# Two program blocks joined: attention heads and the last part of a two-layer kernel, with four decays computed before the norm

## The edit

The five engine programs of the heads become functions (`attend_sp` and so on, bodies unchanged) that are called at the head of the last block's programs, so there is one block where there were two. Single waits are added, three buffers are laid out in another order, and two decays are issued before the norm's root rather than after the silus.

```diff
-            with nc.Block() as block:
-                @block.sync
-                def _(sp):
+            def attend_sp(sp):
...            # the same for attend_pool, attend_pe, attend_act, attend_dve
+            own = s("own", [P, NB, 2, D])
+            cmps = s("f_cmp", [P, 6 * (FI // 4)], BF16)
+            xbt = s("xbt", [P, RB, TB, D])
             da = s("da", [P, RD, CH, S])
-            xbt = s("xbt", [P, RB, TB, D])
             hs = s("hs", [P, RH, CH, S])
-            own = s("own", [P, NB, 2, D])
             sil = s("sil", [P, 2, HF])
             hid = s("f_hid", [P, 2, FI])
             mag = s("f_mag", [P, FI])
-            cmps = s("f_cmp", [P, 6 * (FI // 4)], BF16)
+            TURNS = TB * NB * H
+            OUTPUTS = NB * H + 2
...
                 def _(sp):
+                    attend_sp(sp)
...
                 def _(pool):
+                    attend_pool(pool)
...
                     def skip(b):
                         pool.wait_ge(norm2.xn, (b + 1) * TB)
+                        pool.wait_ge(s_res, (b + 1) * TB)
...
+                    pool.wait_ge(pt_ps, TURNS)
                     scale_inputs(0)
                     scale_inputs(1)
                     pool.wait_ge(ds_in, 16)
+                    pool.wait_ge(wo_used, OUTPUTS)
                     skip(0)
...
                 def _(pe):
+                    attend_pe(pe)
...
                         pe.wait_ge(s_scan, 2 * p + 2)
+                        if p == 0:
+                            pe.wait_ge(s_res, NT)
...
                 def _(act):
+                    attend_act(act)
...
                     act.wait_ge(a_ready, 1)
+                    act.wait_ge(pt_ps, TURNS)
                     scale_inputs(0)
                     decay(0)
                     scale_inputs(1)
                     decay(1)
+                    act.wait_ge(wo_used, OUTPUTS)
+                    decay(2)
+                    decay(3)
                     norm_root(act, 1, norm2)
                     silu(0, 0)
                     silu(0, 1)
-                    decay(2)
-                    decay(3)
...
                 def _(dve):
+                    attend_dve(dve)
...
+                    dve.wait_ge(s_res, NT)
                     norm_stats(dve, 1, norm2)
                     for p in range(NU):
```

More of the change, by code:

```diff
@@ new lines, in attend_sp, with load_piece, load_o @@
+            def attend_sp(sp):
+                def load_piece(n):
+                    if n < GATED:
+                        sp.dma_start(f_raw[:, :], f_weights[:, n * FP:(n + 1) * FP]).then_inc(f_in, 16)
+                        return
+                    for h in range(2):
+                        for c in range(4):
+                            at = 2 * KD * FI + (4 * h + c) * D
+                            sp.dma_start(f_raw[32 * c:32 * (c + 1), h * D:(h + 1) * D],
+                                         f_rows[:, n - GATED, at:at + D]).then_inc(f_in, 16)
+                f_rows = f_weights.rearrange("(q f) c -> q f c", f=4)
+                def load_o(i, u):
+                    sp.dma_start(wo_raw[:, u, :], wo_v[:, bass.ds(2 * i + u, 1), :]
+                                 .rearrange("p h n -> p (h n)")).then_inc(o_in[u], 16)
+                for u in range(2):
+                    load_o(0, u)
+                load_piece(0)
+                for b in range(NB):
+                    for i in range(0 if b else 1, H // 2):
+                        for u in range(2):
+                            sp.wait_ge(raw_free, b * H + 2 * i + u - 1)
+                            load_q(sp, i, u)
+                            load_o(i, u)
+                        n = i + b * (H // 2)
+                        if n < PIECES:
+                            sp.wait_ge(f_split, n)
+                            load_piece(n)
+                        if n == 1:
+                            sp.dma_start(w_xs[:, :, :], w_x.rearrange("(k p) n -> p k n", p=P))\
+                                .then_inc(wx_in, 16)
+                            sp.dma_start(w_ds[:, :], w_dt).then_inc(wd_in, 16)
+                            sp.dma_start(dskip[:, :, :], d_skip.rearrange("(o a) n -> o a n", o=1)
+                                         .broadcast_to([P, 1, D])).then_inc(ds_in, 16)
+                            sp.dma_start(a_neg[:, :, :], a_log.rearrange("(k p) n -> p k n", p=P))\
+                                .then_inc(al_in, 16)
+                            sp.dma_start(bd[:, :], b_dt).then_inc(al_in, 16)
@@ new lines, in attend_pool, with split_o, fetch, split @@
+            def attend_pool(pool):
+                def split_o(i, u):
+                    pool.wait_ge(o_in[u], 16 * (i + 1))
+                    pool.wait_ge(wo_used, 2 * i + (u + 1))
+                    pool.sem_inc(stand, 1)
+                    split_hi(pool, wo_h[:, u, :], wo_raw[:, u, :]).then_inc(wo_hi, 1)
+                    pool.wait_ge(wo_hi, 2 * i + (u + 1))
+                    pool.tensor_tensor(wo_l[:, u, :], wo_raw[:, u, :],
+                                       wo_h[:, u, :].bitcast(F32), ALU.subtract).then_inc(wo_ready, 1)
+                    pool.wait_ge(wq_ready, 2 * i + (u + 1))
+                    pool.wait_ge(wo_ready, 2 * i + (u + 1))
+                    pool.sem_inc(raw_free, 1)
+                def fetch(j):
+                    for m in range(PICKS):
+                        pool.indirect_dma_start(
+                            y_pick[m][:, j, :], None, y_dram,
+                            bass.IndirectOffsetOnAxis(slot[:, j, m:m + 1], 0)).then_inc(y_in, 16)
+                def split(i, more=True):
+                    if not isinstance(i, int) or i > 0:
+                        split_q(pool, i, 1)
+                    split_o(i, 0)
+                    fetching = isinstance(i, int) and i < FETCH
+                    if fetching:
+                        fetch(2 * i)
+                    if more:
+                        split_q(pool, i + 1, 0)
+                    split_o(i, 1)
+                    if fetching:
+                        fetch(2 * i + 1)
+                    if not isinstance(i, int) or i >= PIECES:
+                        return
+                    if i < GATED:
+                        pool.wait_ge(f_in, 16 * (i + 1))
+                        part = slice((i % 2) * FI // 8, (i % 2 + 1) * FI // 8)
+                        hi, lo = (w[:, i // 2 * FI:(i // 2 + 1) * FI]
+                                  .rearrange("p (f g) -> p f g", f=4)[:, :, part] for w in (fw_h, fw_l))
+                        raw = f_raw[:, :].rearrange("p (g f) -> p f g", f=4)
+                    else:
+                        pool.wait_ge(f_in, 16 * (GATED + 8 * (i - GATED + 1)))
+                        hi, lo = (w[:, i * FP:(i + 1) * FP] for w in (fw_h, fw_l))
+                        raw = f_raw[:, :]
+                    pool.tensor_copy(hi, raw).then_inc(f_hi, 1)
+                    pool.wait_ge(f_hi, i + 1)
+                    pool.tensor_tensor(lo, raw, hi.bitcast(F32), ALU.subtract).then_inc(f_split, 1)
+                n = [0]
+                def then(ins):
+                    n[0] += 1
+                    ins.then_inc(y_sum, 1)
+                    pool.wait_ge(y_sum, n[0])
+                def split_x():
+                    pool.wait_ge(wx_in, 16)
+                    split_hi(pool, w_xh[:, :, :], w_xs[:, :, :]).then_inc(wx_split, 1)
+                    pool.wait_ge(wx_split, 1)
+                    pool.tensor_tensor(w_xl[:, :, :], w_xs[:, :, :], w_xh[:, :, :].bitcast(F32),
+                                       ALU.subtract).then_inc(wx_split, 1)
+                def split_d():
+                    pool.wait_ge(wd_in, 16)
+                    split_hi(pool, w_dh[:, :], w_ds[:, :]).then_inc(wd_split, 1)
+                    pool.wait_ge(wd_split, 1)
+                    pool.tensor_tensor(w_dl[:, :], w_ds[:, :], w_dh[:, :].bitcast(F32),
+                                       ALU.subtract).then_inc(wd_split, 1)
+                FETCH = 4
+                assert NT == 2 * FETCH
+                for u in range(2):
+                    pool.wait_ge(y_out[u], 16 * ((BLOCKS - u) // 2))
+                pool.wait_ge(y_last, 16)
+                for i in range(FETCH):
+                    split(i)
+                for j in range(NT):
+                    split(FETCH + j)
+                    pool.wait_ge(y_in, 16 * NT * PICKS)
+                    for m in range(PICKS):
+                        then(pool.tensor_scalar(y_pick[m][:, j, :], y_pick[m][:, j, :],
+                                                rw[:, j, m:m + 1], 1.0, ALU.mult, ALU.mult))
+                    then(pool.tensor_tensor(y_pick[0][:, j, :], y_pick[0][:, j, :],
+                                            y_pick[1][:, j, :], ALU.add))
+                    then(pool.tensor_tensor(acc[:, j, :], acc[:, j, :], y_pick[0][:, j, :],
+                                            ALU.add))
+                    if j == 1:
+                        split_x()
```

(252 more changed lines are left out.)

370 lines of the change are left out of this document (removed).

## The program it belongs to

```python
xn = layernorm(x)                                  # x: 2 x 512 x 256
x = x + sparse_attention(xn) + experts(xn)         # 16 heads of 128; the last product adds o @ wo
xn = layernorm(x)                                  # the second norm
# state space layer: for each of 16 states n and each of 2 sequences b
dA = exp(dt[..., None] * A)                        # "decay"
h  = dA * h + (dt * x)[..., None] * B              # scan over 512 steps
y  = einsum('bdn,bn->bd', h, C);  y = y + xn * D_skip
# sparse feed-forward: 2 of every 4 hidden values are kept
hid = silu(xn @ w_gate) * (xn @ w_up)
x = x + y + keep_2_of_4(hid) @ w_down
```

## Where the time went without the edit

| | |
|---|---|
| profiled execution | 748.98 us, span 747.4 us, mean granted clock 0.972 |
| heads' last step, 556 to 566.5 us (10.50 us) | PE 9.23, DVE 5.03, ACT 2.30, POOL 0.24 us busy |
| start of the last block, 566.5 to 580 (13.50 us) | PE 9.54, DVE 12.60, ACT 13.41, POOL 9.23 us busy |
| 580 to 600 (20.00 us) | PE 18.26, DVE 17.38, ACT 13.72, POOL 12.55 us busy |
| 650 to 700 (50.00 us) | PE 46.55, DVE 49.49, ACT 40.86, POOL 36.14 us busy |

### Profiler output for the unedited kernel

The page is one execution under the profiler, slowest core; times in us unless marked ns, Lnnn a source line. Parts: engine busy times, 40 slices in busy tenths (PEclk is TensorE's granted clock), DMA queues, the critical chain, the costliest instruction groups (busy, mean ns, idle before and its releaser), DMA issues. The chain is left out here.

```text
span 747.4 us, 13606 instructions
## 1 busy us (share of the span) xinstructions
PE 680.8 (91%) x3862; PEld 558.2 (75%) x3863; DVE 588.1 (79%) x1417; ACT 429.1 (57%) x963; POOL 321.4 (43%) x496
## 2 busy tenths in 40 slices
PE   5899999699999997999999989999897987999886
PEld 4788888366666655888888868888785776787775
DVE  5389998655555547888888889988787988999996
ACT  3376666422223224665665666667657688989772
POOL 5211174300001106476566654532215655667665
PEclk9999999899999999999999999999999898999989
DMA  7353463011111103222111111110000000000000
GB/s 254 109 188 107 148 234 130 22 37 49 43 43 42 50 22 110 70 72 84 56 43 42 57 48 39 43 30 29 29 2 0 1 1 1 0 2 22 7 2 29
DMA packets 34981, 42.94 MB, mean 57 GB/s; under 512 B 4720, under 2 KB 31152, under 8 KB 33904
## 3 DMA queue, kind: packets, MB, share of 16 engines
q1 hardware_dynamic: 32336, 35.21, 14.6%
q0 software_dynamic: 2592, 7.08, 2.8%
HBM read 33.10 MB, written 9.18 MB: 57 GB/s over the span
## 5 line engine op out<-in xcount | busy, mean ns | idle before, releaser
L1460 ACT ACTIVATE sc<-sc,nmax 128x128 f32<-128x128 f32 (+3 forms) x128 | 71.5, 559 | 57.6 <-DVE nmax L1527 57.6
L809 PE MATMUL ps<-ew,xT 128*128 x184 | 84.6, 603 | 0.7 <-ACT xT L842 0.4
L2041 DVE TENSOR_TENSOR_SCAN hs<-da,ps 128x512 f32<-128x512 f32 x64 | 74.3, 1199 | 0.5 <-PE ps L1830 0.4
L1386 PE MATMUL ps<-ident,sc 128*128 128x128 f32 x320 | 58.2, 280 | 10.5 <-DVE sc L1536 10.0
L1536 DVE TENSOR_SCALAR sc<-sc,rrec 128x128 f32<-128x128 f32 (+3 forms) x128 | 64.2, 502 | 4.5
L773 POOL DMA_DIRECT2D y_scratch<-e_y x22 | 12.0, 548 | 123.5 <-DVE e_y L872 123.5
L1453 ACT ACTIVATE pT_h<-ps 128x128 fp32r<-128x128 f32 (+3 forms) x128 | 55.2, 431 | 16.3 <-PE ps L1386 13.5
L1541 DVE TENSOR_TENSOR pT_l<-ps,pT_h 128x128 fp32r<-128x128 f32 (+3 forms) x128 | 61.6, 484 | 3.2 <-ACT pT_h L1453 0.9
L591 DVE SCALAR_TENSOR_TENSOR index<-irelu,small,index 128x128 f32<-128x128 f32 (+3 forms) x128 | 63.4, 553 | 0.8 <-ACT irelu L567 0.2
L1527 DVE CUSTOM_DVE_ANT_0 sc<-ps,index 128x128 f32<-128x128 f32 (+3 forms) x128 | 60.8, 482 | 3.5 <-PE ps L59 1.0
L64 POOL TENSOR_SCALAR wq_h<-wq_raw 128x256 fp32r<-128x256 f32 x48 | 20.2, 420 | 98.2 <-PE ps L59 60.3
(11 more groups left out here) (241 smaller groups left out, 2170.3 us busy)
## 6 DMA issues: line engine op xcount, KB each, us to landing
ew<-in_L_experts SPq DMA_DIRECT2D x8, 1536.0 KB
wq_raw<-in_L_attn_wq SPq DMA_DIRECT2D x32, 128.0 KB, 2.2
wo_raw<-in_L_attn_wo SPq DMA_DIRECT2D x32, 128.0 KB, 2.2
slots_scratch<-zero_row SPq DMA_DIRECT2D x1, 2944.0 KB, 10.9
xg<-slots_scratch SPq DMA_DIRECT2D x23, 128.0 KB, 2.0
y_scratch<-e_y POOLq DMA_DIRECT2D x22, 128.0 KB, 2.0
wq_raw<-in_L_attn_wq_idx SPq DMA_DIRECT2D x16, 128.0 KB, 2.2
xg<-in_L_mlp SPq DMA_DIRECT2D x8, 256.0 KB, 2.6
```

The source lines that it names most:

```text
L809: last = pe.matmul(ps[:, bank, :], xT[:, u, k, :], ewf[:, bass.ds(e * WE + (at + k * HE), HE)], start=k == 0, stop=k == KD - 1)
L1386: last = pe.transpose(ps[:, PT0 + j % 2, n * P:(n + 1) * P], pr[:, u, j, n * P:(n + 1) * P], ident[:, :])
L1460: act.activation(pr[:, u, j, 0:width(j)], sc[:, u, j, 0:width(j)], ACT.Exp, bias=nmax[:, u, j:j + 1], scale=-1.0, accum_out=rowsum[:, u, j ...
L2041: dve.tensor_tensor_scan(hs[:, p % RH, k, :], da[:, p % RD, k, :], ps[:, DB + k, :], 0.0, ALU.mult, ALU.add).then_inc(s_scan, 1)
```

## Expected

The prediction took VectorE to bound the kernel at the seam. About 0.9 us from three of its waits and an estimated 0.5 us from later waits made 1.4 us: 750.57 to about 749.2 us, range 746.7 to 751.2.

## Timing with the edit

The edit hardly moved the run time (-0.27%).

The new kernel takes 748.05 us (median of 20 runs, 745.63 to 752.41), the kernel before 750.73 us in the same comparison (20 runs, 748.24 to 752.78). The ratio is 0.9973, 95% interval 0.9961 to 0.9986: faster by 2.0 us, between 1.1 and 2.9.

The account below looks back on a forecast made before the run.

Parts of the forecast that it names:

- VectorE sets the pace at the seam and only its waits can shrink: From the heads' last sums to the end VectorE is nearly always busy; its work stays as it is.
- Three waits of VectorE, 0.9 us together: At the seam, three VectorE gaps go: 0.33 us, 0.25 counted of up to 0.41, and 0.28; about 0.9 us.
- The meeting: At the seam, where engines wait before being let go; VectorE's 0.33 us gap there was to go.
- the wait for the first scan's inputs: VectorE's gap of up to 0.41 us before the first scan; 0.25 counted, as TensorE's up-projection must come first.
- the wait for the root: VectorE's 0.28 us gap before the reciprocal was to go, as the root is done earlier.
- the early starts of ScalarE and GpSimd are mostly slack, as the sums don't move: At the seam, most of their earlier work wins nothing: the second norm needs sums that still end at 565.85.
- An estimated 0.5 us from TensorE's earlier scaled input and VectorE's later waits: Third unit's scaled input some 3 us earlier, shrinking TensorE's 2.41 us wait and perhaps VectorE's 2.5 and 1.9 us waits.
- The way to a slower time: Second unit: exponential's table load delays ScalarE's magnitudes, TensorE's clock falls; 1.28 us each, end near 752.5; slower chance 0.07.

## Looking back

### Why the prediction was right in its direction, and where it was wrong

**The main cause.** The new kernel is 2.0 us faster (ratio 0.9973, interval 0.9961 to 0.9986), and its trace shows 2.12 us won at the seam of the two former blocks, between the heads' last sums and the scan of the third unit (16.44 to 14.32 us; a unit is one state of one sequence). Two chains ended at that scan at nearly the same time, and the change shortens both. One is VectorE's own: the four scalings of the second norm took 2.75 us because GpSimd's skip term (the product of the normed rows with D_skip) ran over them, and take 1.59 now that GpSimd starts early. The other is ScalarE's: scaled inputs, decays, root and silus up to the magnitudes by which the feed-forward picks its values, which it now starts during the heads' last products, with four decays done ahead. Neither alone gives the whole. From the sums to the third unit it took:

| | GpSimd waits for the sums | GpSimd early |
|---|---|---|
| ScalarE waits for the sums, two decays ahead | 16.21 | 16.22 |
| ScalarE early, two decays ahead | not run | 15.17 |
| ScalarE early, four decays ahead | 15.52 | 14.32 |

(In the cell with both waiting, TensorE waits too; TensorE's early start was not tested alone.) ScalarE's early start is worth 1.05 us and the order of decays 0.85 where GpSimd is early; GpSimd's early start is worth 1.20 us where ScalarE is early with four decays ahead, and nothing where it waits. The joined block and the layout alone gave 0.23 us. These seam times are from one trace each; the whole times of the variants (747.6 to 749.6 us) lie too close to rank the middle ones. With GpSimd alone held the kernel took 747.76 us, and with the skip term alone put back over the scalings 747.62, no more than the new kernel's 748.05: GpSimd's share is shown at the seam, not in the whole time. With ScalarE waiting it took 749.5 to 749.6 us, and the intervals of the ratio reach 1.

**That VectorE sets the pace at the seam and only its waits can shrink: half right.** It does set the pace: in the new trace it runs without a gap from the sums to the third unit. But its work shrank too. Four operations of unchanged shape took 1.16 us less. With GpSimd's skip term put back over them, they took 2.58 us, and 2.71 with GpSimd held back. And it does not set the pace alone: with ScalarE held, VectorE waited for it.

**Three waits of VectorE, 0.9 us together: the waits went, the sum was a little less.** The meeting (0.33), the wait for the first scan's inputs (0.41) and the wait for the root (0.28) are gone. But the first scan is only 0.34 us earlier, for the operation ahead of it, 128x4 elements, went from 0.24 to 0.69 us, now itself under GpSimd's skip term. With the skip term moved behind it, it took 0.17 us and the scan began another 0.52 us sooner.

**That the early starts of ScalarE and GpSimd are mostly slack, as the sums don't move: wrong, and this is the step that failed.** The sums don't move, but what follows does not hang on them alone. In the kernel before, VectorE waited only 0.16 us for ScalarE's magnitudes (its operation before ended at 578.31 us, the first on them began at 578.47), so a second chain ended just behind its own; with VectorE's chain shortened and ScalarE held it became 1.10 us. When ScalarE would start was forecast well: its table load for the root was to come 3.4 us after the start of the sums and came at 3.08. But the prediction gave the order of the decays no price at the seam; with the old order put back, VectorE waited 0.79 us.

**An estimated 0.5 us from TensorE's earlier scaled input and VectorE's later waits: about that in this pair of traces, from other waits.** TensorE's wait of 2.41 us did go, as the scaled input came 4.35 us earlier (3 were forecast). Behind the third unit the new trace gains another 0.60 us up to its last operation (163.07 to 162.47 us), but as a sum of larger pieces: the wait for the second tile's magnitudes 2.55 to 1.82 us, that for the step sizes' magnitudes (L1087) 0.67 to 2.12, the later one for the step sizes (L1093) 1.86 to 1.85, and a wait of 1.62 us for a silu near the end gone. With GpSimd held that last wait was there again. The same stretch took 162.0 to 164.8 us in the five variants. What decides these was not isolated, and that the forecast 0.5 came out is luck.

**The way to a slower time, a table load of ScalarE in the second unit that delays VectorE and brings TensorE a lower clock: the load came and cost nothing at the seam.** It stands 12.16 us after the start of the sums, 1.28 us long, and behind the magnitudes that it was to delay; no wait of VectorE lies behind it before the third unit, and TensorE's granted clock stayed at 1.00 there. The price given for this way was summed wrongly as well: 750.57 and twice 1.28 less 0.9 make 752.2 us, not 752.5.

**The number: near, in part by luck.** 749.2 us was forecast, 1.4 us faster than 750.57; measured is 2.0 us by the ratio (1.1 to 2.9), 748.05 us by the median, and 1.4 lies in that interval. At the seam 0.9 us was forecast and 2.12 came: 0.34 up to the first scan (0.58 forecast); 1.55 from there to the second, where 0.28 was forecast for the root and nothing for the scalings, which gave 1.16; and 0.23 to the third, mostly the 0.16 us for which VectorE had waited for the magnitudes. How much of the 2.12 reaches the whole time is not shown more closely than by the interval. The profiled execution of the new kernel came to the seam 2.22 us later than that of the kernel before, in the heads' steps, whose programs the change leaves as they are, so that these two differ by only 0.49 us in all (748.98 and 748.49).

### What to carry to other kernels

Before calling an early start slack, follow two chains to the next place where they meet and see how far the second lies behind the first: here it was 0.16 us, and of the 1.89 us that the early starts and the order of the decays won together, ScalarE's part gave 0.69 without GpSimd's early start, and GpSimd's early start nothing without ScalarE's part. Ask what an engine freed early will run beside: the same operation of VectorE cost 0.40 or 1.53 us depending on what GpSimd did at that moment. A variant's whole time may hide a difference of one us that its timeline, counted from a common event, can show: in the new kernel and in the one with two decays ahead, whose VectorE did the same work up to there, the second unit came at 8.88 and 8.90 us.

### What the runs showed of the hardware

VectorE's tensor-scalar operations between buffers (128x256, 0.40 us when undisturbed) waited out GpSimd operations that ran beside them. In the kernel before, one took 1.53 us and ended 0.14 us behind GpSimd's tensor-tensor operation, which itself kept its 1.29 us. It had begun at 571.37, 0.15 us before the end of the GpSimd operation ahead (570.24 to 571.52), and went on through the next. VectorE is not always kept out between two GpSimd operations: with the skip term moved onto the scalings, the first scaling began at 569.82, 0.41 us before the end of one (568.95 to 570.22), took 0.56 us and was through 0.15 us behind it; the second, from 570.29, waited out the next (570.19 to 571.51) and took 1.36. A GpSimd tensor-scalar operation was waited out in the same way, but it is shorter: in the new kernel the first scaling began with one (572.86 to 573.33), took 0.62 us and ended 0.15 us behind it. So the four took 1.59 us there, and 1.38 with none beside them (ScalarE held). It goes the other way round too: in the kernel before, the second scaling, from 572.83, kept its 0.40 us, and the GpSimd tensor-scalar operation that began at 572.85 took 0.64 us rather than 0.47. The Trainium skill, "SBUF — State Buffer", section "Who interferes with whom", states that a VectorE operation in a two-port mode and a GpSimd operation share one pair of ports, and that whichever is first holds it for its whole instruction while the other fully blocks. The scalings' 1.53 and 1.36 us agree with that; in which mode they ran, no row shows.

The granted clock of TensorE falls at other places in the two kernels. Busy times and clock in stretches (columns: stretch, its length, busy us of PE, PEld, DVE, ACT and POOL with instructions, PEclk, DMA share, GB/s), before and then after:

```profile
574.44:579.44 5.00, 2.48 (x15) 1.79 (x14) 4.85 (x8) 4.99 (x10) 1.39 (x4) 0.92 0.00 0
579.44:584.44 5.00, 4.79 (x19) 4.10 (x18) 5.00 (x8) 5.00 (x12) 3.39 (x3) 0.50 0.00 0
```

```profile
576.66:581.66 5.00, 3.90 (x24) 2.72 (x22) 5.00 (x9) 4.97 (x10) 0.52 (x1) 1.00 0.00 0
581.66:586.66 5.00, 2.28 (x16) 1.69 (x16) 4.96 (x8) 4.97 (x9) 5.00 (x6) 1.00 0.00 0
...
601.66:606.66 5.00, 3.93 (x21) 3.72 (x22) 4.96 (x9) 4.27 (x7) 5.00 (x6) 0.71 0.00 0
```

Before, TensorE idled at half of the time in the second unit (2.48 us busy of 5), and the clock then stood at the lower of its two levels, 1.2 of 2.4 GHz (0.50), for 5 us. After, it was busy 3.90 us of 5 in the stretch that answers to it, kept the full clock, and lost it some 25 us later. A stretch of such idling does not settle it by itself: in the next 5 us it was busy for only 2.28, and the clock stayed at 1.00 up to 601.66. VectorE was as busy in the stretch at the low clock (5.00 us of 5) as beside it, so it did not wait for the slower TensorE there.
